# Exp in two halves, and Relu on ScalarE with a separate product with Wlin in the last layer

### Which function is being tuned?

```python
embed_x = emb_table[X + offsets[None, :]]             # 2048 x 39 x 64
att = embed_x
for i in range(3):                                    # _mhsa
    q, k, v = (x @ Wq, x @ Wk, x @ Wv), split in 2 heads of 32
    attn = softmax(einsum('bihd,bjhd->bhij', q, k))   # 39 x 39 for an example and head
    att = relu(einsum('bhij,bjhd->bihd', attn, v) + x @ Wr)
att_output = relu(att.reshape(B, 39 * 64) @ Wlin)
h = relu(relu(embed_x.reshape(B, 39 * 64) @ W1 + b1) @ W2 + b2)
return sigmoid(att_output + relu(h @ W3 + b3))
```

### What does the change do?

Exp of a unit becomes two operations, each of half the columns, and each waits for its half of the differences alone. Its semaphore counts twice for a unit, and VectorE's sum waits for both. Relu of the last layer is done by ScalarE from PSUM into SBUF as in the other layers. VectorE's product with `Wlin` reads and writes SBUF, in step u + 3 in place of u + 2, and the sums over fields begin one step later. TensorE's order in the last layer is that of the other layers: `x @ Wr`, then the transposes.

```diff
@@ -61,7 +61,7 @@
     WS = 4
     L2_LAST = L2_AT + len(L2_PARTS) - 1
 
-    SUM_AT = 0
+    SUM_AT = 1
     W3_AT = 2
 
 
@@ -254,7 +254,7 @@
 
         def outputs(u):
 
-            return u // NU * (NU - UL) + min(u % NU + 1, NU - UL)
+            return u + 1
 
         def last_outputs(u):
 
@@ -514,24 +514,15 @@
                         at_least(pe, pt_ready, 2 * (u - 1) + h + 1)
                         product(XB[h][:, 0:C], layer_of(s), h * 128, s % XS).then_inc(y_ps, 1)
                     dense(t, ts)
-                transposes_last = u < 1 or layer_of(u - 1) < L - 1
-                if 0 <= u < TOTAL and not transposes_last:
-                    pe.wait_ge(pn_ready, u + 1)
-                    for j in range(2):
-                        pe.wait_ge(y_ready, min(2 * s + j + 1, 2 * TOTAL))
-                        transposes(u, j)
                 if 0 < u <= TOTAL:
-                    if layer_of(u - 1) == L - 1:
-                        pe.wait_ge(lin_mult, last_outputs(u - 1))
-                    else:
-                        pe.wait_ge(x_new, outputs(u - 1))
+                    pe.wait_ge(x_new, outputs(u - 1))
                 if 0 <= u < TOTAL:
                     if chunk_at(s - 1):
                         pe.wait_ge(embT_ready, chunk_count(*chunk_at(s - 1)))
                     product(Ob[:, 0:C], layer_of(u), 256, u % XS)
                 if chunk_at(s):
                     embedding(*chunk_at(s), u < 0)
-                if 0 <= u < TOTAL and transposes_last:
+                if 0 <= u < TOTAL:
                     pe.wait_ge(pn_ready, u + 1)
                     for j in range(2):
                         pe.wait_ge(y_ready, min(2 * s + j + 1, 2 * TOTAL))
@@ -601,7 +592,7 @@
             for s in range(STEPS):
                 t, ts = tile_step(s)
                 u = s - NEW_AT
-                if 0 <= u < TOTAL and layer_of(u) < L - 1:
+                if 0 <= u < TOTAL:
                     act.wait_ge(o_ps, u + 1)
                     if layer_of(u) == 0:
                         at_least(act, lin_sum, (u // NU - 1) * UL + u % UL + 1)
@@ -620,8 +611,9 @@
                 u = s - EXP_AT
                 if 0 <= u < TOTAL:
                     at_least(act, pn_ready, u)
-                    act.wait_ge(sd_ready, 2 * u + 2)
-                    nc.scalar.activation(pe_sb[:], sd[:], ACTF.Exp).then_inc(e_ready, 1)
+                    for j in range(2):
+                        act.wait_ge(sd_ready, 2 * u + j + 1)
+                        nc.scalar.activation(pe_sb[:, regions(j)], sd[:, regions(j)], ACTF.Exp).then_inc(e_ready, 1)
                     at_least(act, o_ps, u - VS + 1)
                     for j in range(2):
                         nc.scalar.copy(v_sb[:, u % VS, :, regions(j), :], sv_values[:, :, regions(j), :]).then_inc(v_ready, 1)
@@ -701,13 +693,9 @@
 
             def weighted(u):
 
-                dve.wait_ge(o_ps, u + 1)
-                if chunk_at(u + PV_AT):
-                    dve.wait_ge(embT_ready, chunk_count(*chunk_at(u + PV_AT)))
-                nc.vector.scalar_tensor_tensor(out=weighted_outputs(u),
-                                               in0=Ob[:, 0:C].rearrange("q (p f) -> q p f", f=F), scalar=0.0,
-                                               in1=wl[:, None, :].to_broadcast([128, UP, F]),
-                                               op0=ALU.max, op1=ALU.mult).then_inc(lin_mult, 1)
+                dve.wait_ge(x_new, outputs(u))
+                nc.vector.tensor_tensor(weighted_outputs(u), weighted_outputs(u),
+                                        wl[:, None, :].to_broadcast([128, UP, F]), ALU.mult).then_inc(lin_mult, 1)
 
             def summed(u):
 
@@ -729,14 +717,14 @@
                 for j in range(2):
                     dve.wait_ge(sv_ps, 2 * s + j + 1)
                     nc.vector.tensor_reduce(mx[:, regions(j), :], sv_scores[:, regions(j)], AX.X, ALU.max).then_inc(mx_ready, 1)
-                at_least(dve, e_ready, s)
+                at_least(dve, e_ready, 2 * s)
                 for j in range(2):
                     gs = regions(j)
                     dve.wait_ge(mx_ready, 2 * s + j + 1)
                     nc.vector.tensor_tensor(sd[:, gs], sv_scores[:, gs],
                                             mx[:, gs, :, None].to_broadcast([KR, G // 2, H, F]),
                                             ALU.subtract).then_inc(sd_ready, 1)
-                u = s - PV_AT
+                u = s - NEW_AT
                 if u >= 0 and layer_of(u) == L - 1:
                     weighted(u)
                 if s + LEAD < TOTAL:
@@ -747,7 +735,7 @@
                     summed(t * NU - UL + ts - SUM_AT)
                 if u >= TOTAL - UL:
                     summed(u)
-                dve.wait_ge(e_ready, s + 1)
+                dve.wait_ge(e_ready, 2 * s + 2)
                 nc.vector.tensor_reduce(den[:], pe_sb[:], AX.X, ALU.add).then_inc(den_ready, 1)
                 dve.wait_ge(den_ready, s + 1)
                 nc.vector.reciprocal(rd[:], den[:]).then_inc(rd_ready, 1)
@@ -764,7 +752,7 @@
                 if ts == W3_AT and t > 0:
                     dense_output(t - 1)
             dense_output(TILES - 1)
-            for u in range(TOTAL - PV_AT, TOTAL):
+            for u in range(TOTAL - NEW_AT, TOTAL):
                 weighted(u)
                 summed(u)
             dve.wait_ge(fin_pe, 1)
```

### What did one profiled run look like?

How to read it: one execution, slowest core, us unless ns; L and a number is a source line. 1 busy time by engine, 2 the same in 40 slices (tenths; PEclk the granted TensorE clock), 3 DMA queues, 4 the chain that set the end, 5 groups by cost and what they waited for, 6 DMA issues and landing times.

```text
span 1948.6 us, 105327 instructions
## 1 busy us (share of the span) xinstructions
PE 1880.9 (97%) x44960; PEld 1663.1 (85%) x44960; DVE 1688.9 (87%) x3771; ACT 1358.1 (70%) x3993; POOL 899.0 (46%) x949
## 2 busy tenths in 40 slices
PE   1799999999999999999999999999999999999998
PEld 0688888888888888888888888888888888888887
DVE  5688889898898989889898898989989898898987
ACT  2576777767777776777767777677777767677675
POOL 7654454545445454554545445454454545444000
PEclk9999999999999999999999999999999999999998
DMA  5111111111111111111111111111111111110000
GB/s 159 32 31 31 31 29 34 28 33 30 31 33 28 34 28 32 31 30 34 28 32 30 31 32 28 34 28 32 32 30 34 29 33 30 30 33 25 20 21 17
DMA packets 67862, 64.73 MB, mean 33 GB/s; under 512 B 24056, under 2 KB 54792, under 8 KB 67400
## 3 DMA queue, kind: packets, MB, share of 16 engines
q1 hardware_dynamic: 47432, 37.52, 6.6%
q0 software_dynamic: 19968, 20.49, 5.5%
HBM read 27.24 MB, written 0.01 MB: 14 GB/s over the span
## 4 chain that ended last, share of the span: by engine, by line
PE 92%; DVE 3%; POOL 2%; issue 2%; ACT 1%; DMA 0%; ACTq 0%; POOLq 0%
PE SV L481 21%; PE Ob L498 14%; PE X L467 14%; PE X L460 9%; PE X L462 5%; PE X L461 5%; PE Mb L435 4%; PE Mb L436 4%; PE Mb L437 4%; PE Ob L460 3%; PE Ob L462 3%; PE Ob L461 3%; POOL emb L356 2%; PE Ob L426 2%; PE Mb L453 1%
## 5 line engine op out<-in xcount | busy, mean ns | idle before, releaser
L356 POOL DMA_INDIRECT emb<-L_rec_emb_table,idx_t x624 | 662.6, 1062 | 665.1 <-PE Ob L498 479.9
L751 DVE TENSOR_REDUCE den<-sd 103x16 f32<-103x624 f32 x384 | 308.2, 803 | 186.2 <-ACT sd L624 181.5
L481 PE MATMUL SV<-yv,xs 64*39 64x142 f32 x12288 | 453.5, 285 | 2.5 <-ACT v_sb L627 1.4
L481 PEld LDWEIGHTS SV<-yv,xs 64*39 64x39 f32 x12288 | 344.2, 112 | 54.8 <-issue 28.1
L467 PE MATMUL X<-ident,pn 103*103 103x103 f32 x3072 | 343.3, 254 | 2.5 <-ACT yv L618 2.1
L608 ACT ACTIVATE xs<-Ob 128x312 f32<-128x312 f32 x256 | 110.6, 432 | 329.6 <-PE Ob L498 329.6
L498 PEld LDWEIGHTS Ob<-pt,v_sb 39*32 39x32 f32 x12288 | 265.2, 106 | 85.1 <-issue 84.0
L467 PEld LDWEIGHTS X<-ident,pn 103*103 103x103 f32 x3072 | 321.8, 171 | 18.4 <-issue 8.9
L731 DVE TENSOR_REDUCE mx<-SV 103x8 f32<-103x312 f32 x768 | 332.4, 474 | 5.3 <-PE SV L481 5.3
L736 DVE TENSOR_TENSOR sd<-SV,mx 103x312 f32<-103x312 f32 x768 | 331.2, 473 | 0.1
L333 POOL COPY xs<-embT 64x256 f32<-64x256 f32 x300 | 229.2, 764 | 213.9 <-PE Ob L498 93.9
(11 more groups left out here) (81 smaller groups left out, 2752.2 us busy)
## 6 DMA issues: line engine op xcount, KB each, us to landing
v_x<-v_sb SPq DMA_DIRECT2D x768, 39.0 KB
emb<-L_rec_emb_table,idx_t POOLq DMA_INDIRECT x624, 2.5
xs<-L_rec_W SPq DMA_DIRECT2D x19, 256.0 KB, 3.5
w<-L_rec_W SPq DMA_DIRECT2D x1, 512.0 KB
idx_in<-r_X SPq DMA_DIRECT2D x1, 312.0 KB, 4.0
b_b<-L_rec_b SPq DMA_DIRECT2D x1, 256.0 KB
b_b<-L_rec_b SPq DMA_DIRECT2D x1, 128.0 KB
w_b<-L_rec_W SPq DMA_DIRECT2D x1, 128.0 KB
```

The source lines that it names most:

```text
L356: nc.gpsimd.indirect_dma_start(out=emb[:, n % ER, f % 2 * D:(f % 2 + 1) * D], out_offset=None, in_=table, in_offset=bass.IndirectOffsetOnA ...
L481: last = nc.tensor.matmul(SV[64 * b:64 * b + F, at:at + YR], x_pair(u, e, p), yv[64 * e:64 * e + D, l, p, :], start=True, stop=True, skip_ ...
L751: nc.vector.tensor_reduce(den[:], pe_sb[:], AX.X, ALU.add).then_inc(den_ready, 1)
```

### How long did it take before?

| | |
|---|---|
| time, median of 3 runs | 1948.36 us (1948.05 to 1951.98) |
| span of the profiled execution | 1948.6 us |
| TensorE (PE) busy | 1880.9 us, 97% of the span |
| VectorE (DVE) busy | 1688.9 us, 87% |
| ScalarE (ACT) busy | 1358.1 us, 70% |
| GpSimd (POOL) busy | 899.0 us, 46% |
| granted TensorE clock, mean | 0.997 of full speed |

### What happened to the run time?

Run time stayed within half a per cent, up by 0.32%.

The changed kernel takes 1956.34 us (median of 7 runs, 1948.61 to 1958.34) against 1948.55 us before (median of 7, 1948.05 to 1951.98). The ratio is 1.0032, 95% interval 1.002 to 1.0044: slower by 0.32%. The medians are 7.8 us apart; the ratio is drawn from all the runs. The profiled execution took 1954.41 us, with a span of 1952.5 us.

The account below looks back on a forecast made before the run. The prediction took TensorE to bound the kernel, busy for 97% of the span. With half the losses likely hidden, it summed 1948.4 + 2.6 = 1951.0 us, range 1940 to 1964.

Parts of the forecast that it names:

- TensorE bounds the kernel: Whole kernel: TensorE busy for 97% of the span, chain of waits through it for 92%, so little to win.
- Exp in halves gains nothing: ScalarE before Exp: it idles only 5.9 us there, so the first half starts no sooner despite VectorE's 186.2 us idle.
- the second Exp's start-up costs 0.05 us: ScalarE, each unit: an estimated second start-up, up to 384 x 0.05 = 19 us if on the path.
- its loss would go by VectorE's sum: VectorE's sum waits for both Exp halves; any loss from the second start-up was placed there, up to 19 us.
- that path: Strongest slower case: Exp, later through the Relu, delays release of the scores' PSUM by 0.2 us, 16 us, giving 1964 us.
- the Relu in the last layer delays Exp by 0.3 us: Last layer, about five steps a tile with smaller dense-net pieces: a 0.1 us average wait, 16 x 5 x 0.1 = 8 us.
- The 0.17 us of idle time ahead of the copies into `yv`: ScalarE, last layer: its little room before those copies, against an added Relu of about 0.43 us in 128 steps.
- the earlier Relu wins nothing at the wait for `Ob`: Wait for Ob that ScalarE's Relu ends earlier: already hidden, so no gain.
- the Relu adds 0.4 us at the end: End of the kernel: the Relu lengthens the last chain by about 0.4 us.
- half the losses hidden: Final sum: half of the forecast losses likely hidden, leaving 2.6 us added to 1948.4 us.
- the likeliest class, within 0.2%: Whole kernel: chance 0.44 of a time within 0.2%, against 0.21 faster and 0.35 slower.

### Why was the prediction right in the sign and the range, and wrong in the cause?

The main cause: the second Exp stands in ScalarE's queue ahead of the copies into `v_sb`, which release the PSUM that TensorE's next scores need. It delays them by 0.093 us in each of 384 units, and steps with less time to spare pass that on to TensorE. With Exp in halves alone the kernel took 1957.19 us against 1949.42, ratio 1.0034 (1.0021 to 1.0047), as much as the whole change with 1.0032 (1.002 to 1.0044); with the whole change, but the first of those copies moved between the halves, the kernel took 1946.68 us against 1952.33, ratio 0.9974 (0.9962 to 0.9986). With Exp whole, an added copy of one column on ScalarE cost 13.2 us when it stood ahead of the copies into `v_sb` (1962.65 us against 1949.42), and nothing clear of the noise when it stood behind them (1951.62 us, ratio 1.0009, 0.9995 to 1.0022).

- That TensorE bounds the kernel and that the matmuls are unchanged: right. Its busy time is 1880.0 us after and 1880.9 us before.
- That Exp in halves gains nothing, because ScalarE comes to it late: right. ScalarE's idle time before Exp was 5.9 us and became 1.3 us, and VectorE's wait before its sum went from 186.2 us to 193.8 us.
- That the second Exp's start-up costs 0.05 us, and that its loss would go by VectorE's sum: this step failed, in the size and in the path. The 0.05 us was worked out from no row. From the start of Exp to the next operation passed 0.717 us in place of 0.624, so the price was 0.093 us. The page "Perfetto Trace Analysis" of the Trainium skill, in "Optimizing Scalar/DVE Operations", gives about 93 ns of overhead for an operation of ScalarE on SBUF. The trace agrees, with 0.093 us. And the loss went by the release of the scores' PSUM. With Exp in halves alone it lay in the first two layers, where no Relu was moved: their steps became 0.029 and 0.041 us longer in the profiled execution, those of the third 0.002. The prediction had that path, but only for the Relu.
- That the Relu in the last layer delays Exp by 0.3 us and costs about 8 us in the steps with little of the dense net: this step failed too. With Relu, product and TensorE's order as changed and Exp whole, the kernel took 1950.82 us against 1949.42, ratio 1.0001 (0.999 to 1.0013). In the last five steps of a tile Exp came 0.12 us later behind the scores ahead of it, not 0.3, and the step became 0.015 us longer, not 0.1: about 1.2 us in 80 steps in place of 8. The 0.17 us of idle time ahead of the copies into `yv` was that of a single step; the step behind it has none. Whether the Relu costs more together with the second Exp, no run shows.
- That VectorE's product with Wlin is as long from SBUF: right, 476 ns against 473.
- That the earlier Relu wins nothing at the wait for `Ob`: right. TensorE's idle time before it writes `Ob` again was 0.8 us in the whole run and became 1.3 us.
- That the Relu adds 0.4 us at the end: right. From the last attended values to TensorE's next product passed 1.63 us after and 1.17 us before.
- The sum of 1951.0 us, with half the losses hidden, came out 5.3 us low, and the likeliest class, within 0.2%, was not the one measured. Nor does the sum follow from its terms: half of 8 + 0.4 us is 4.2, not 2.6, which gives 1952.6 us. The price of the Relu, which was not paid, stood in the sum in the place of that of the second Exp, which was. So the sign came out for another reason than the one given, and that is luck.

The same section of that page of the Trainium skill says that dividing instructions may let work end sooner where ScalarE or VectorE, though not saturated, make other engines idle. ScalarE was busy for 70% here, yet the trace shows the other outcome: the first half could not start earlier, and the next operation in the queue, the one TensorE waited for, started later.

### What carries over to other kernels?

Before an operation is divided, look at the idle time of its own engine ahead of it: if there is none (5.9 us in 384 units here), the first part starts no sooner, and only the second start-up is left. Then look at what stands behind it in the same queue, not only at who reads its result: here the next copy released a PSUM buffer, and its place was worth more than either part of the change (ratio 0.9974 in place of 1.0032 for the same operations). And read the distance from release to start over all steps, since the list of idle times can show 0.8 us where 7.8 us are lost.

### What did the runs show of the hardware that was not expected?

The traces of the kernels before and after have single stalls of TensorE for which the profile shows no wait. The largest of the steady part lies near 175 us. The weight loads' timeline before and after, each with the idle time ahead of it:

```profile
176.25 0.80 PEld L467 LDWEIGHTS X<-ident,pn 103*103 103x103 f32 x8 [2.26 <-issue]
```

```profile
175.01 0.80 PEld L467 LDWEIGHTS X<-ident,pn 103*103 103x103 f32 x8 [2.48 <-issue]
```

It is there in both, 2.26 and 2.48 us, and in the six other kernels that were run, at 174 to 178 us, with 2.3 to 2.8 us. In the kernel after, the mean granted clock of the stretch from 160 to 200 us was 0.96 (the last three columns are clock, DMA share and GB/s):

```profile
160.00:200.00 40.00, 37.41 (x900) 33.24 (x890) 33.13 (x75) 27.12 (x89) 18.58 (x19) 0.96 0.12 31
```

so for a part of it TensorE ran at the lower of its two levels, 1.2 GHz in place of 2.4. In the kernel before the same stretch shows 1.00:

```profile
160.00:200.00 40.00, 38.12 (x930) 32.97 (x929) 35.66 (x81) 26.54 (x78) 18.50 (x21) 1.00 0.12 30
```

This is not the cause of the loss: the kernel with the copy between the halves has the same 0.96 there, and is the fastest of all.

```profile
160.00:200.00 40.00, 37.48 (x862) 33.31 (x848) 33.04 (x76) 27.29 (x88) 20.12 (x19) 0.96 0.13 31
```

Nor does the clock of the whole run account for the loss: among executions of one group of runs with a mean granted clock of 0.996, the kernel with Exp in halves alone took 1955.5 us in the mean of four and the kernel before 1950.6 us in the mean of eleven. What decides between 0.96 and 1.00 stays open.
